# First cross-attention: denominators turned with the values, division after the turn, at block 6

## What was changed

For the first cross-attention alone, the reciprocals over 512 columns and GpSimd's product are gone. The denominators, which stand 32 times each, are turned by TensorE into the second bank of the turn's pair; VectorE then takes the reciprocals of 16 numbers per partition, multiplies the turned values with them, and adds the product to x. The turn stands at block 6 (the seventh) instead of block 11.

```diff
+        rden_turned, share_step = sb("rden_turned", [P, QT * HPC]), sem("share_step")
...
+        o_share = rden.rearrange("p (n d) -> p n d", d=HD)
...
-        END = {"rden": range(4, 8), "out": 11}
+        END = {"rden": range(4, 8), "out": 11 if proj_t is not None else 6}
...
                 elif item[0] == "turn":
-                    pe.wait_ge(o_ready, v - 1)
+                    pe.wait_ge(o_kept, v - 1)
+                    pe.wait_ge(den_kept, v - 1)
+                    for qt in range(QT):
+                        pe.transpose(out[:, 1, qt * P:(qt + 1) * P], den[:, qt * P:(qt + 1) * P], g.ident[:, :])
                     for qt in range(QT):
                         mm = pe.transpose(out[:, 0, qt * P:(qt + 1) * P], o_norm[:, v % 2, qt * P:(qt + 1) * P], g.ident[:, :])
...
             def keep_den(b):
                 act.wait_ge(added, (b + 1) * NK)
 
-                if b >= 1:
+                if b >= 1 and proj_t is None:
+                    act.wait_ge(filled, out_at[b - 1] + 1)
+                elif b >= 1:
                     act.wait_ge(rden_ready, b * len(END["rden"]))
                 act.copy(den[:, :], den_bank[:, 0:GROUP]).then_inc(den_kept, 1)
...
                 elif item[0] == "turn":
-                    dve.tensor_tensor(xt, out[:, 0, 0:GROUP].rearrange("p (t c) -> p t c", c=P), xt, ALU.add).then_inc(freed, 1)
+                    dve.reciprocal(rden_turned[:, :], out[:, 1, 0:GROUP].rearrange("p (n d) -> p n d", d=HD)[:, :, 0]
+                                   ).then_inc(share_step, 1)
+                    dve.wait_ge(share_step, 2 * (v - 2) + 1)
+                    dve.tensor_tensor(o_share, out[:, 0, 0:GROUP].rearrange("p (n d) -> p n d", d=HD),
+                                      rden_turned[:, :].rearrange("p (n o) -> p n o", o=1).to_broadcast([P, QT * HPC, HD]),
+                                      ALU.mult).then_inc(share_step, 1)
+                    dve.wait_ge(share_step, 2 * (v - 2) + 2)
+                    dve.tensor_tensor(xt, rden.rearrange("p (t c) -> p t c", t=QT), xt, ALU.add).then_inc(freed, 1)
...
-                if k in END["rden"] and v >= 2:
+                if k in END["rden"] and v >= 2 and proj_t is not None:
...
             def normalise(b):
+                if proj_t is None:
+                    return
```

## What the kernel has to compute

```python
query, key, value = (layernorm(x), ctx_1024, ctx_1024)
q = _split_heads(query @ Wq.T, h)
k = _split_heads(key @ Wk.T, h)
v = _split_heads(value @ Wv.T, h)
attn = jnp.einsum('bhnd,bhmd->bhnm', q, k) * scale
attn = jax.nn.softmax(attn, axis=-1)
x = x + jnp.einsum('bhnm,bhmd->bhnd', attn, v).transpose(0, 2, 1, 3).reshape(B, Nq, C)
```

## The kernel as it stood

| what | before |
|---|---|
| median of 3 runs | 1419.47 us |
| profiled execution, its own time | 1430.49 us |
| its span, slowest core (all: 1412.7 to 1428.7) | 1428.7 us |
| PE busy in the span | 1142.8 us (80%) |
| DVE busy | 1092.3 us (76%) |
| ACT busy | 823.3 us (58%) |
| POOL busy | 530.2 us (37%) |
| PE busy in 780 to 820 us | 38.39 of 40 us |
| DVE busy in 780 to 820 us | 32.02 of 40 us |
| granted clock, 780 to 820 us | 1.00 |
| granted clock, 960 to 990 us | 0.64 |

### Profiler output for the unedited kernel

The page is one execution under the profiler, slowest core; times in us unless marked ns, Lnnn a source line. Parts: engine busy times, 40 slices in busy tenths (PEclk is TensorE's granted clock), DMA queues, the critical chain, the costliest instruction groups (busy, mean ns, idle before and its releaser), DMA issues. The chain is left out here.

```text
span 1428.7 us, 23017 instructions; the slowest of 8 cores (1412.7 to 1428.7 us)
## 1 busy us (share of the span) xinstructions
PE 1142.8 (80%) x9024; PEld 518.3 (36%) x9024; DVE 1092.3 (76%) x1435; ACT 823.3 (58%) x1425; POOL 530.2 (37%) x318
## 2 busy tenths in 40 slices
PE   5678788678675696599999999992599999995584
PEld 2222132132131152122232222331367777774153
DVE  4889999999998866867788887856766666553874
ACT  3587678667756434355666666670167655552272
POOL 0989989989999912000000000012400000002002
PEclk9899789799787787578999999995799999998596
DMA  6254354552555328200000000000011110003400
GB/s 169 75 126 112 97 125 101 122 129 80 132 132 141 91 61 183 46 1 1 2 2 2 1 2 2 2 2 12 21 45 34 36 47 5 9 9 60 114 3 7
DMA packets 51989, 83.60 MB, mean 59 GB/s; under 512 B 10552, under 2 KB 31690, under 8 KB 51882
## 3 DMA queue, kind: packets, MB, share of 16 engines
q1 hardware_dynamic: 49786, 82.13, 23.5%
q10 hardware_dynamic: 2096, 0.01, 0.1%
HBM read 60.19 MB, written 6.20 MB: 46 GB/s over the span
## 5 line engine op out<-in xcount | busy, mean ns | idle before, releaser
L1432 ACT ACTIVATE xa_att_probs<-psum 128x512 f32<-128x512 f32 (+1 forms) x468 | 256.5, 595 | 164.1 <-PE psum L1345 162.1
L788 DVE TENSOR_TENSOR_SCAN ssm_h<-psum,ssm_state,ssm_dbx 128x512 f32<-128x512 f32 x256 | 307.4, 1262 | 20.1 <-ACT psum L669 8.4
L556 POOL TENSOR_TENSOR ssm_dbx<-ssm_u,ssm_rows 128x1024 f32<-128x1024 f32 x128 | 299.7, 2367 | 12.2 <-DVE ssm_h L788 8.5
L1481 DVE TENSOR_REDUCE xa_att_tops<-psum 128x2 f32<-128x802 f32 (+1 forms) x240 | 223.9, 982 | 66.7 <-PE psum L1301 65.9
L906 PE MATMUL psum<-ssm_h,ssm_sum_states 128*64 128x512 f32 x512 | 178.0, 748 | 89.0 <-DVE ssm_h L797 65.0
L669 ACT ACTIVATE psum<-ssm_delta,ssm_a_neg 128x512 f32<-128x512 f32 x256 | 172.3, 686 | 88.8 <-DVE ssm_h L788 88.2
L1522 POOL TENSOR_TENSOR xnT<-xnT 128x512 f32<-128x512 f32 (+1 forms) x10 | 11.7, 1167 | 460.5 <-DVE xnT L1512 460.5
L1345 PE MATMUL psum<-xa_qs,xa_ks 128*32 128x512 f16 (+1 forms) x2040 | 158.6, 377 | 4.4 <-DVE xa_qs L1487 4.1
L1367 PE MATMUL psum<-xa_att_probs,xa_att_ones 128*32 128x512 f32 (+3 forms) x1040 | 131.9, 574 | 5.1 <-ACT xnT L1414 5.1
L564 POOL TENSOR_TENSOR ssm_h<-ssm_h,ssm_rows 128x1024 f32<-128x1024 f32 (+1 forms) x64 | 120.9, 1889 | 3.6 <-ACT ssm_state L682 3.5
L906 PEld LDWEIGHTS psum<-ssm_h,ssm_sum_states 128*64 128x64 f32 x512 | 39.3, 159 | 218.3 <-DVE ssm_h L797 88.8
(11 more groups left out here) (277 smaller groups left out, 1830.8 us busy)
## 6 DMA issues: line engine op xcount, KB each, us to landing
ssm_rows<-ssm_bc_rows SPq DMA_DIRECT2D x128, 256.0 KB, 4.3
ssm_delta<-early SPq DMA_DIRECT2D x28, 256.0 KB, 4.2
ssm_u<-early SPq DMA_DIRECT2D x28, 256.0 KB, 5.9
xa_qs<-xa_q_scratch SPq DMA_DIRECT2D x12, 256.0 KB, 11.3
xa_ks<-xa_k_scratch SPq DMA_DIRECT2D x3, 800.5 KB
xa_ks<-context_keys_scratch SPq DMA_DIRECT2D x3, 800.5 KB, 11.5
X<-in_x SPq DMA_DIRECT2D x4, 512.0 KB, 13.4
early<-in_ctx_t SPq DMA_DIRECT2D x2, 800.5 KB, 7.6
```

Of the source, the lines that this page charges most:

```text
L556: pool.tensor_tensor(dbx[:, s % 2, i:i + 2, :], u[:, half, i:i + 2, :], rows[:, s % ROWS, 0:1, :].to_broadcast([P, 2, W]), ALU.mult).then_ ...
L788: dve.tensor_tensor_scan(h[:, s % HS, i, :], da_bank[(s * ND + i) % DA][:, :], dbx[:, s % 2, i, :], state[:, at:at + 1], ALU.mult, ALU.add ...
L1432: act.activation(probs[0:rows, at % PROBS, i * TOGETHER:(i + 1) * TOGETHER, :].rearrange("p h q -> p (h q)"), score_place(n)[0:rows, :], A ...
L1481: dve.tensor_reduce(tops[:, pair, qt, :, c], out[:, :, 0:width], AX_X, ALU.max).then_inc(freed, 1)
```

## Measured

New time over old: 1.0066, so slower.

| what | before | after |
|---|---|---|
| median | 1419.95 us (4 runs) | 1429.20 us (4 runs, 1428.63 to 1430.43) |
| ratio after / before, 95% interval | | 1.0066 [1.0054, 1.0079] |
| span of the profiled execution | 1428.7 us | 1426.8 us |
| DVE busy | 1092.3 us | 1074.2 us |
| POOL busy | 530.2 us | 519.9 us |

The changed kernel is slower by about 9 us (by the interval 7.7 to 11.2 us). One of the four runs before took 1524.31 us and, as a slow one, is left out of the ratio, as such runs are in the experiments too. The two profiled spans do not show the difference: the profiled execution of the kernel before took 1430.49 us, since on its slowest core the granted clock was 0.81 and 0.90 in two stretches of this stage.

What follows compares the result with a forecast made beforehand. TensorE, busy 38 to 39 of every 40 us in fixed order, was taken to set the pace. Transposes +4.1, wait before the turn +6.6 and tail -2.7 gave +8.0 us; with a little taken off, 1426.5 us, range 1420.5 to 1430.5.

Steps and rivals of the forecast that it cites:

- TensorE sets the pace; VectorE's relief counts for nothing in the steady units: Steady units: TensorE waits for neither removed work; its 7.0 us of ring-bank waits fall in blocks without reciprocals, so nothing counted.
- Four more transposes for each unit cost 0.58 us, 4.1 us in all: TensorE, seven units ahead of the tail: four added transposes cost 0.58 us per unit, +4.1 us.
- Behind two chunks the turn finds both pairs of banks in use, and TensorE stands 1.1 us in six units, 6.6 us: Block 6: the turn waits until VectorE has reduced the first chunk, 1.1 us in each of six units, +6.6 us.
- VectorE's three steps would release the pair in time for the next chunks: Behind the turn in block 6: VectorE's three steps end before the pair of banks is wanted again; no cost counted.
- The tail gains 2.7 us: Tail: the last addition starts about 3.3 us after the point from which 6.0 us passed before, -2.7 us.
- Nothing happens behind the stage: Work after the stage: the prediction's sum held no term for it; removing GpSimd's product was given no effect there.
- The strongest way to the other side: Relieved VectorE is never behind, 7.0 us of ring waits go, the turn's pair is free: 1413.9 us; faster by over 0.2%: 0.08.
- the three named terms: Added transposes +4.1 us, TensorE's wait before the turn in block 6 +6.6 us, tail -2.7 us; sum +8.0 us.
- the unnamed one: Effect behind the stage, where VectorE waits for GpSimd; the prediction gave it no term and no size.

## Afterwards

### Why the prediction was right, and where it was not

The change made the kernel slower by 9.3 us (1419.95 to 1429.20 us, ratio 1.0066 [1.0054, 1.0079]); 1426.5 us was forecast. The main cause has two parts of nearly equal size: TensorE stands 1.08 us before the turn in each of six units, and behind the stage VectorE stands 4.9 us for GpSimd. With the turn moved to a place of its own, the stretch from the first steady unit to the work behind the stage shrank by 6.3 us (341.7 to 335.4 us); with one tiny GpSimd operation added ahead of the end it shrank by 5.1 us (to 336.5 us); with both it was 330.3 us, against 331.0 us before the change, and the whole time was that of the kernel before (ratio 1.0004 [0.9961, 1.0046]). The prediction saw the first part and missed the second.

- *TensorE sets the pace; VectorE's relief counts for nothing in the steady units.* Right. TensorE's waits for free ring banks were 7.2 us before and after. When the reciprocals of the kernel before were cut from 128 columns to 4, they were still 7.2 us, and the unit went from 45.99 to 45.96 us.
- *Four more transposes for each unit cost 0.58 us, 4.1 us in all.* Right in kind, too large. The 0.58 us were taken from the old turn as a whole, from its start to TensorE's next work; with eight transposes that took 1.02 us, so four more cost 0.44 us. Where the turn waits for nothing, the unit is 0.38 us longer than before the change; with 0.44 us for the last unit that makes 2.7 us.
- *Behind two chunks the turn finds both pairs of banks in use, and TensorE stands 1.1 us in six units, 6.6 us.* Right: the trace shows 1.08 us each time, 6.5 us in all, and moving the turn away gave 6.3 us. The forecast that VectorE's three steps would release the pair in time for the next chunks held too.
- *The tail gains 2.7 us.* Right in kind, too small: 3.8 us from the copy of the last denominators to the end of the last addition. I had counted the eight transposes at the low clock that four had before the change. There TensorE had stood 5.6 us, the granted clock over the four was 0.50 (1.2 GHz, the lower of its two levels), and they took 1.09 us; in the changed kernel it stood 0.8 us, the granted clock was 1.00 (2.4 GHz), and all eight took 1.07 us. VectorE's three steps took 1.7 us.
- *Nothing happens behind the stage.* This step was not in the sum at all, and it is the one that failed: it was put at nothing without a reason. GpSimd's product was counted as work off the path whose removal costs and gains nothing. But it was also the first ordinary operation behind GpSimd's reduction over partitions, and carried the change of program that GpSimd needs between the two, 22 us ahead of need. Without it that change, 6.7 us, falls to the first operation behind the stage, on the path. From the last addition to the search of the absolute maximum passed 5.5 us before the change and 10.7 to 11.5 us after it, over the eight cores; with the added small operation it was 5.9 us. The 0.3 us that stay are a later start of VectorE in the next block, and their cause is open.
- *The strongest way to the other side: VectorE, relieved, is never behind, TensorE's waits for ring banks go, and the kernel takes 1413.9 us.* It is refuted by the same numbers as above: those waits stayed at 7.2 us, and the unit with the short reciprocals at 45.96 us.

That the forecast time came close is in part luck, since two misses worked against each other: the three named terms were put at 8.0 us and measure 2.7 + 6.3 - 3.8 = 5.2, and the unnamed one adds 5.2 (core 0). The stretch grew by 10.4 us on that core, somewhat more than the median time did (9.3 us); the interval of the time, 7.7 to 11.2 us, holds both.

### What to carry to other kernels

Work taken off VectorE, which does not set the pace here, gave nothing but in the tail, while instructions added to TensorE, which does, were paid in every unit. So when work is moved to the engine that sets the pace, ask what each new item in its fixed order must wait for, and put an item that is slow to release its buffer, or that comes third in a ring of two, into a place of its own. Before an operation is deleted as off the path, look at what it carried besides its result; here an engine's change of program rode on it, and one tiny operation at the right place costs 0.2 us and gives 5 back. And put the turn back in its old place only after costing it anew: with three VectorE steps behind it, block 11 gave back 4.1 us where a free place gave 6.3.

### What the runs showed of the hardware

Between an ordinary operation and its reduction over partitions GpSimd stood idle for 5.6 to 7.8 us, in either direction, on core 0 of every trace here (where nothing else held it), and the profile books it as idle by "issue"; its only sign is a pair of MODIFY_POOL_CONFIG instructions of under 0.1 us on its sequencer. A CAST behind a reduction ran without it (reduction at 969.78 us, CAST at 970.04 us, the next TENSOR_TENSOR only at 977.59 us, in the kernel before). It was not paid ahead of time: with nothing else for GpSimd to do for 37 us it still began only when the next ordinary operation came up, at 965.9 us with the start of the next block, 6.7 us before that could start, while before the change a pending operation that waited for VectorE let it pass under the wait. The Trainium skill, "GPSIMD Engine Reference", section 2.1 (Instruction dispatch), says that the first call to a freshly loaded kernel pays a load of about 6 us; this trace agrees for the reduction (5.74 us of idle time in front of it) and shows the same price for the way back (6.7 us from the MODIFY_POOL_CONFIG to the operation).

A reciprocal on VectorE took 0.94 us for 128 columns, where a product of 512 columns took 0.69 us; for 16 columns read from PSUM it took 0.26 us.

In the tail TensorE had stood 5.58 us before the turn in the kernel before, and the granted clock over its four transposes was 0.50 (they took 1.09 us); with short reciprocals it had stood 2.56 us, and the clock was 0.75 (0.74 us); in the changed kernel it had stood 0.80 us, and the clock was 1.00 (eight transposes in 1.07 us).
